# Sixteen feed-forward batches written out in place of a loop over pairs

## What was changed

The loops of all engines in the feed-forward stage become Python loops, so that every batch stands in the program. The attention stage has its own loop, which stays as it is.

```diff
             def over_batches(eng, batch):
-                batch(0, 0, False)
-                with eng.Fori(1, B - 2, 2) as b:
-                    batch(b, 1, False)
-                    batch(b + 1, 0, False)
-                batch(B - 1, 1, True)
+                for b in range(B):
+                    batch(b, b % 2, b == B - 1)
...
                 load_x(2)
                 outputs(0, False)
-                with sp.Fori(1, B - 2) as b:
+                for b in range(1, B - 2):
                     regroup_x(b + 1)
                     load_x(b + 2)
                     outputs(b, False)
```

## The computation

```python
def _L0_ffn_ref(x, W1, b1, quantum_phases, quantum_weights_real, quantum_weights_imag, W2, b2):
    hidden = jnp.einsum('bsd,df->bsf', x, W1) + b1          # 512 -> 2048
    imag = w_imag * jnp.sin(theta + hidden * 0.1)
    q = hidden + (jnp.cos(theta) * w_real + jnp.sin(theta) * w_imag) * imag * 0.1
    return jnp.einsum('bsf,fd->bsd', jax.nn.relu(q), W2) + b2   # 2048 -> 512
x = x + jnp.tanh(g_xattn[0]) * xattn(_layernorm(x), ctx_1024, ...)
x = x + jnp.tanh(g_ffn[0]) * _L0_ffn_ref(_layernorm(x), ...)
```

## Where the time went without the edit

| quantity | us |
|---|---|
| median of 3 runs (lowest, highest) | 2230.28 (2228.26, 2232.8) |
| the profiled execution's own time | 2231.27 |
| its span | 2229.5 |
| PE busy | 2183.2 (98%) |
| DVE busy | 1438.1 (65%) |
| ACT busy | 1211.1 (54%) |
| POOL busy | 397.8 (18%) |

### Profiler output for the unedited kernel

One profiled execution on the slowest core, in us unless ns is written; L12 is line 12 of the kernel. 1 busy time (PEld: TensorE's weight loads), 2 busy tenths in 40 slices (PEclk: granted clock), 3 DMA queues, 4 the chain that ended last, 5 costly groups with the idle time before them and its releaser, 6 DMA issues.

```text
span 2229.5 us, 30530 instructions
## 1 busy us (share of the span) xinstructions
PE 2183.2 (98%) x10385; PEld 1825.2 (82%) x10385; DVE 1438.1 (65%) x2596; ACT 1211.1 (54%) x3571; POOL 397.8 (18%) x329
## 2 busy tenths in 40 slices
PE   8989999999999989999999999999999999999999
PEld 6778888888888867888888788788888878888887
DVE  4566776676677648656656666566566566665654
ACT  3477777777777746444454444444444444544444
POOL 4033343333333311101101001011011010010110
PEclk9999999999999999999999999999999999999999
DMA  7513233333323334312223123122131231231210
GB/s 223 184 38 98 81 87 87 99 83 83 99 80 88 92 127 113 76 53 61 64 51 76 58 57 76 58 38 75 44 72 57 57 77 57 57 76 54 41 38 19
DMA packets 267311, 170.29 MB, mean 76 GB/s; under 512 B 189124, under 2 KB 203817, under 8 KB 267167
## 3 DMA queue, kind: packets, MB, share of 16 engines
q1 hardware_dynamic: 265775, 167.62, 28.2%
q0 software_dynamic: 960, 0.64, 0.2%
q10 hardware_dynamic: 432, 0.04, 0.0%
HBM read 108.86 MB, written 59.38 MB: 75 GB/s over the span
## 4 chain that ended last, share of the span: by engine, by line
PE 60%; DVE 1%; ACT 1%; DMA 1%; issue 0%; SPq 0%; ACTq 0%
PE m_bank L56 30%; PE pair_bank L56 30%; DVE w_split L1355 0%; DMA w_chunk<-in_L_ffn_W_dram 0%; DMA quad_scratch<-x_in 0%; DVE hidden L1388 0%; ACT relu L1315 0%; DVE turns L1384 0%; SPq L1199 0%; ACT hidden L1324 0%; ACT turns L1326 0%; DVE sine L1381 0%; DVE stats L173 0%; ACT w_split L1311 0%; DVE relu L1371 0%
## 5 line engine op out<-in xcount | busy, mean ns | idle before, releaser
L56 PE MATMUL m_bank<-xT,w_split 128*128 128x512 f32 x3072 | 740.7, 390 | 13.3 <-issue 9.4
L56 PE MATMUL pair_bank<-w_split,relu 128*128 128x512 f32 x3072 | 738.5, 389 | 3.6 <-DVE relu L1371 3.5
L56 PEld LDWEIGHTS m_bank<-xT,w_split 128*128 128x128 f32 x3072 | 577.5, 188 | 135.7 <-issue 11.5
L56 PEld LDWEIGHTS pair_bank<-w_split,relu 128*128 128x128 f32 x3072 | 576.2, 188 | 125.5 <-issue 3.8
L1331 ACT ACTIVATE sine<-turns 128x512 f32<-128x512 f32 x256 | 161.8, 632 | 386.2 <-DVE turns L1384 386.2
L1007 ACT ACTIVATE exps<-pair_bank,exp_bias 128x77 f32<-128x77 f32 x1024 | 319.5, 368 | 61.6 <-DVE exp_bias L1053 61.5
L1315 ACT ACTIVATE relu<-hidden 128x512 fp32r<-128x512 f32 x256 | 161.9, 632 | 348.3 <-PE m_bank L56 265.0
L1371 DVE SCALAR_TENSOR_TENSOR relu<-hidden,relu 128x512 fp32r<-128x512 f32 x256 | 181.2, 708 | 212.6 <-ACT relu L1315 212.6
L1388 DVE SCALAR_TENSOR_TENSOR hidden<-sine,sine_gain,hidden 128x512 f32<-128x512 f32 x256 | 197.2, 770 | 169.9 <-ACT sine L1331 169.9
L1007 ACT ACTIVATION_READ_ACCUMULATOR exps<-pair_bank,exp_bias 128x1 f32 x1024 | 255.4, 249 | 0.0
L193 POOL TENSOR_TENSOR rstd<-var_eps,minus_half 128x4 f32<-128x4 f32 x32 | 38.3, 1196 | 1202.2 <-DVE var_eps L189 1202.2
(11 more groups left out here) (117 smaller groups left out, 1918.8 us busy)
## 6 DMA issues: line engine op xcount, KB each, us to landing
x_in<-in_x_dram SPq DMA_DIRECT2D x16, 1024.0 KB, 5.7
residual<-in_x_dram SPq DMA_DIRECT2D x64, 256.0 KB, 2.7
x_scratch<-residual SPq DMA_DIRECT2D x64, 256.0 KB, 2.1
x_in<-x_scratch SPq DMA_DIRECT2D x16, 1024.0 KB, 5.6
residual<-x_scratch SPq DMA_DIRECT2D x64, 256.0 KB, 3.8
out_dram<-residual SPq DMA_DIRECT2D x64, 256.0 KB, 2.1
quad_scratch<-x_in SPq DMA_DIRECT2D x60, 256.0 KB, 5.6
x_in<-quad_scratch SPq DMA_DIRECT2D x60, 256.0 KB, 4.7
```

The source lines that it names most:

```text
L56: mm = pe.matmul(out, stationary(s), moving(m), start=first and n == 0, stop=last and n == len(PASSES) - 1)
```

## On the chip

About level: a run takes 0.42% less time than it did.

The kernel with all batches written out took 2219.34 us (median of 5 runs, 2217.78 to 2220.93), the kernel before 2228.26 us in the runs beside it. The ratio is 0.9958, with a 95% interval of 0.9945 to 0.9972. The medians differ by 8.9 us; the ratio stands for 9.4 us, with 6 to 12 us as its interval. The profiled execution took 2220.93 us, its span is 2219.1 us, 10.4 us less than before.

The account below looks back on a forecast made before the run. The prediction took TensorE to bound the feed-forward stage: 2230.3 us less 9.4 us of gaps at six jumps gives 2220.9, set to 2220.5 us as weight-load gaps were larger, with a range from 2217 to 2225 us.

Parts of the forecast that it names:

- TensorE bounds the stage: Feed-forward stage: TensorE is busy throughout except a few gaps, 90 matmuls in 20 us; lost time cannot be made up.
- The six gaps put down to issue: TensorE from 900 us on: 9.4 us of matmul idle comes from the loop's six jumps back and goes with them.
- The instructions right behind the jump are there, the next ones come late: TensorE's loop: how a jump back makes its gap, 1.37 us in the one looked at, 7 matmuls into a product.
- what a jump back costs: TensorE's feed-forward loop: the six gaps, 9.4 us in all, read as the price of its six jumps back.
- Written-out code adds nothing: Feed-forward stage: fetching instructions in a straight line for 16 batches opens no new gaps; nothing added to the time.
- The rival: TensorE, 14 batches: one 1.6 us instruction gap each costs 22 us, time 2243 us; chance of slower by over 0.2% 0.05.
- The sum: Whole kernel: 2230.3 - 9.4 = 2220.9 us, then 2220.5 as a jump may cost slightly more than its matmul gap.

Follow-up runs that it names:

- the prefetch hint: Kernel before, all loops kept; TensorE's loop alone gets a prefetch hint for its closing branch at the top of each turn; 2219.08 us, ratio 0.9957.
- a longer turn: Against the kernel before, TensorE's loop takes four batches a turn from slot 16, batches 13 to 15 written out, other engines looping; 2219.44 us, ratio 0.995.

## Afterwards

### Why the prediction was right

The main cause of the gain is that TensorE no longer stands idle while instructions are fetched behind the jumps back of its feed-forward loop. Six such gaps, 9.4 us of matmul idle in all, are gone, and the time fell from 2228.26 to 2219.34 us, ratio 0.9958 (0.9945 to 0.9972).

- TensorE bounds the stage, so that idle time of it is worth its full length: right. From the first matmul behind the first jump back to the one matmul in the last batch that waits for VectorE, TensorE took 1135.18 us before and 1124.04 us after, 11.1 us less, while its busy time from 900 us on stayed at 1316.2 before and 1315.3 us after. With TensorE alone written out and the other engines looping as before, the kernel took 2219.77 us, the whole gain.
- The six gaps put down to issue belong to the six jumps back: right. Seven loops of one turn each, with all registers and closing branches but no jump back, took 2219.2 us and showed no such gap.
- "The instructions right behind the jump are there, the next ones come late": right in the main, and the runs give it a size. Instructions come in blocks of 16 KB, and the reading of the gap's place, 7 matmuls behind the loop's head, is that a block ended there and the next one had to come in; one instruction transfer ran in just that time. At three of the six jumps even the turn's first weight load came 0.2 to 0.4 us late. The first weight load out of that next block started 3.34 us after the turn's first one, and the code ahead of it lasted about 1.8 us. With the head moved so that 32 instructions lie ahead of the block's end, the matmul gaps vanished (2219.63 us) and 1.0 us of the 11.1 was left, though as much was fetched: 64 transfers on TensorE's instruction queue after 900 us against 63.
- The step that was too general is "what a jump back costs". A jump by itself costs nothing that shows here. With the loop's head moved to slot 16 of a block, so that 240 instructions follow in it, all six jumps stayed, the body of 1,582 instructions was kept on the engine (10 instruction transfers after 900 us in place of 63), and the kernel took 2219.72 us; counted between the same two matmuls it took 1124.05 us, as the written-out code does to 0.01 us. The gaps stood where two things came together: a body that is fetched again in every turn, and a head that lies just ahead of a block's end. That the second is needed is shown by the head with 32 instructions to the block's end. The first was not tried by itself, as slot 16 took away both.
- Written-out code adds nothing: right. Written out, TensorE's program needs 45 instruction transfers after 900 us, fewer than the loop's 63, and no matmul gap is put down to issue. The rival, straight code that runs out of instructions once in each batch, would have shown 14 gaps; there is none.
- The sum took 9.4 us for the matmul gaps and 0.4 us more for the weight loads, and came to 2220.5 us. This is the right term, somewhat too small. The stage lost 11.1 us, near the 11.5 us for which the weight loads stood idle before: 1.57 + 1.89 + 1.60 + 1.78 + 1.91 + 1.88 = 10.6 us in the six gaps, and 0.9 us at the head of three turns. The matmul gaps understate it, as a matmul's modelled end runs past the start of the next one: at the gap of 1.37 us the matmuls fell 1.53 us behind those of the written-out code.
- That the forecast came within 1.2 us of the measured 2219.34 us is in part luck. It started from 2230.3 us, and the kernel before took 2228.26 us in the runs beside the change; from there the same sum gives 2218.5 us. Both lie in the range. The match of 9.4 us of gaps with 9.4 us from the ratio is a chance one too, with an interval of 6 to 12 us.

The Trainium skill, "Runtime: NRT & Kernel Launch", section "Instruction fetch mechanics", says that a taken branch whose target lies outside the two blocks at hand forces a fetch before execution goes on. The traces of the looped kernel agree on the fetch, with 53 instruction transfers between 1080 and 2100 us, though what held the matmuls up was the block behind the target's. They do not agree on the two blocks: a loop over seven blocks was run six more times with no fetch of it, so more than two blocks stay within TensorE's reach, and by this measurement the loop needn't be written out. The same section gives TensorE room for 2048 instructions, which is eight blocks; here a body that touches seven stayed and one that touches eight did not.

What stays open: the prefetch hint also removed the gaps (2219.08 us), but the fetches of the body went with them (9 transfers), so whether it keeps the body on the engine or only changes where the body lies was not settled. That seven blocks stay and eight don't rests on two places of the head, slots 16 and 224; the slots between, above all those around 210, where the count of blocks changes, were not tried. Nor was it tried whether the slot of the head in the kernel before, worked out here from where the gaps stand, is exactly 239.

### What to carry to other kernels

On an engine that bounds a stage, look for idle time put down to issue that comes back once in every turn of a loop, at the same few instructions behind the head, and count the transfers on the engine's instruction queue: more of them than the straight code needs means that the body is fetched again. That alone cost little here: with 32 instructions between the loop's head and the end of its block, 64 transfers went with 1.0 us, against 11.1 us with some 16 instructions. The cure is worth the sum of those gaps and no more, and here moving the head within its block, a hint, a longer turn and writing the loop out all gave the same 9 to 11 us. So a loop whose body stays on the engine is no slower than written-out code, and the shorter program can be kept.

### What the runs showed of the hardware

- TensorE's gaps at a jump depend on where the loop's code lies: with the head at slot 16 or 224 there was no matmul gap, with the head by slot 239, some 16 instructions ahead of the block's end, 1.37 to 1.71 us at each of six jumps.
- About 3.3 to 3.7 us pass from the turn's first weight load to the first one out of the next block (3.28 to 3.65 us at the six gaps of the kernel before, 3.54 us at the first jump with slot 224); code ahead of a block's end that lasts as long hides most or all of the fetch.
- Six jumps back cost TensorE nothing that shows while the body stayed on the engine: 1124.05 us between the same two matmuls with the head at slot 16, 1124.04 us written out.
- A body that touched seven blocks was kept on the engine for seven turns (10 transfers after 900 us, none between 1080 and 2100 us); one that touched eight was fetched in each (64).
